# Spare tiles of a mixture-of-experts list get output rows of their own, and a register wait is carried by another instruction

**Profiler page.** One profiled execution on the slowest core, in us unless ns is written; L12 is line 12 of the kernel. 1 busy time (PEld: TensorE's weight loads), 2 busy tenths in 40 slices (PEclk: granted clock), 3 DMA queues, 4 the chain that ended last, 5 costly groups with the idle time before them and its releaser, 6 DMA issues. The chain is left out here.

```text
span 892.2 us, 13509 instructions
## 1 busy us (share of the span) xinstructions
PE 705.4 (79%) x3713; PEld 540.7 (61%) x3713; DVE 605.2 (68%) x1615; ACT 448.3 (50%) x967; POOL 547.2 (61%) x418
## 2 busy tenths in 40 slices
PE   1688798788699899989979998999948645757780
PEld 0346566567568678766867686777837534545560
DVE  2649968989988998999899889986633421313130
ACT  2574675575676686656666674675423111212120
POOL 1225333745646678787878786787784765456564
PEclk9988797798698899999999997999977786979795
DMA  5000001111124525642564435446556767567552
GB/s 162 0 1 0 1 25 36 48 53 56 48 61 138 146 64 123 179 119 36 132 161 119 93 91 136 110 107 154 139 124 160 180 139 176 123 122 161 117 96 21
DMA packets 80504, 88.30 MB, mean 99 GB/s; under 512 B 7360, under 2 KB 66928, under 8 KB 80432
## 3 DMA queue, kind: packets, MB, share of 16 engines
q1 hardware_dynamic: 53760, 60.83, 24.0%
q0 software_dynamic: 26672, 26.62, 16.6%
HBM read 54.49 MB, written 32.93 MB: 98 GB/s over the span
## 5 line engine op out<-in xcount | busy, mean ns | idle before, releaser
L446 POOL DMA_INDIRECT out<-xs x142 | 228.9, 1612 | 106.2 <-issue 51.0
L423 POOL DMA_INDIRECT rows<-payload,pos x128 | 133.7, 1045 | 46.3 <-issue 33.1
L858 DVE SCALAR_TENSOR_TENSOR xbc<-T,table,xbc 128x511 f32<-128x511 f32 (+2 forms) x192 | 141.8, 746 | 9.0 <-ACT xbc L595 4.5
L1073 DVE SCALAR_TENSOR_TENSOR xs<-FX,xs 128x128 f32<-128x128 f32 x142 | 43.0, 344 | 102.3 <-PE FX L1391 93.4
L637 ACT ACTIVATE sg<-FG,wt 128x256 f32<-128x256 f32 x142 | 59.4, 471 | 100.9 <-PE FG L1378 97.8
L1391 PE MATMUL FX<-wt,hid 128*128 128x128 f32 x568 | 93.8, 315 | 18.3 <-DVE hid L1065 18.2
L1391 PEld LDWEIGHTS FX<-wt,hid 128*128 128x128 f32 x568 | 79.0, 215 | 28.6 <-DVE hid L1065 21.3
L1378 PE MATMUL FG<-xt,wt 128*128 128x256 f32 x284 | 84.2, 424 | 14.8 <-DMA wt<-in_wt 14.3
L1065 DVE SCALAR_TENSOR_TENSOR hid<-FV,wt,sg 128x256 f32<-128x256 f32 x142 | 61.9, 477 | 47.4 <-ACT sg L637 29.0
L1378 PE MATMUL FV<-xt,wt 128*128 128x256 f32 x284 | 84.4, 425 | 11.6 <-DVE hid L1065 11.4
L644 ACT ACTIVATE xt<-FX 128x256 f32<-128x256 f32 x71 | 27.2, 383 | 126.4 <-PE FX L1368 105.7
(11 more groups left out here) (181 smaller groups left out, 1411.6 us busy)
## 6 DMA issues: line engine op xcount, KB each, us to landing
wt<-in_wt SPq DMA_DIRECT2D x71, 386.0 KB
xs<-rows SPq DMA_DIRECT2D x71, 258.0 KB
x<-in_x SPq DMA_DIRECT2D x8, 512.0 KB, 3.8
out<-x SPq DMA_DIRECT2D x8, 512.0 KB
rows<-pad SPq DMA_DIRECT2D x9, 258.0 KB, 4.5
out<-xs POOLq DMA_INDIRECT x142
rows<-payload,pos POOLq DMA_INDIRECT x128
gate_a<-gates SPq DMA_DIRECT2D x8, 128.0 KB
```

Of the source, the lines that this page charges most:

```text
L423: pool.indirect_dma_start(d["rows"], bass.IndirectOffsetOnAxis(ap=pos[:, k, n:n + 1], axis=0), payload[:, n, :], None).then_inc(scattered, 16)
L446: pool.indirect_dma_start(d["out"], bass.IndirectOffsetOnAxis(ap=xs[:, t % XSR, c, PAY - 1:PAY].bitcast(U32), axis=0), xs[:, t % XSR, c, 0 ...
L858: last = nc.vector.scalar_tensor_tensor(out=xbc[:, t, k, tap:L], in0=T[:, k, 0:L - tap], scalar=w, in1=xbc[:, t, k, tap:L], op0=ALU.mult, ...
```

**Timings so far.**

| | before |
|---|---|
| median of three runs | 890.63 us (890.28 to 921.32) |
| the profiled execution | 894.06 us, its span 892.2 us |
| GpSimd (POOL) busy | 547.2 us, 61% |
| TensorE (PE) busy | 705.4 us, 79% |
| VectorE (DVE) busy | 605.2 us, 68% |
| `out<-xs`, line 446, 142 indirect DMAs | 228.9 us busy, 106.2 us idle just before them |

**Reference program.**

```python
def _moe(x, Wg, W1, b1, W2, b2, W3, b3):
    xt = x.reshape(-1, Hm)
    topv, topi = jax.lax.top_k(xt @ Wg.T, K)              # K = 2 of E = 8
    w = jax.nn.softmax(topv, axis=-1)
    comb = jnp.einsum('tke,tk->te', jax.nn.one_hot(topi, E, dtype=x.dtype), w)
    g = jnp.einsum('th,efh->etf', xt, W1) + b1[:, None, :]
    v = jnp.einsum('th,efh->etf', xt, W2) + b2[:, None, :]
    h = jax.nn.silu(g) * v
    eo = jnp.einsum('etf,ehf->eth', h, W3) + b3[:, None, :]
    return jnp.einsum('eth,te->th', eo, comb).reshape(Bm, Sm, Hm)
...
h = _layernorm(x) * (1 + ca) + sa
x = x + ga * mamba2(h)
h = _layernorm(x) * (1 + cb) + sb
return x + gb * _moe(h, ...)
```

**Change tried.**

`DUMP` gets two blocks of 256 rows, and a spare tile reads the one of its parity. Their rows carry numbers of two blocks of output rows of their own (`out` grows from one block behind the real rows to three). A spare tile's value in `turn_of` is now that of a tile that does not open an expert's list. The register wait was carried by a one-column `tensor_tensor` that incremented `turn_passed`, which GpSimd then waited for; now it stands ahead of a register addition, and the value of the next tile is loaded one tile ahead. The blocks are filled at the start, out of the ring `xs`.

```diff
             def load_rows(t):
...
+                if t == 0:
+                    sp_.wait_ge(dump_set, 32)
...
-                r = sp_.value_load(tile_row[0:1, t:t + 1], min_val=0, max_val=DUMP)
+                r = sp_.value_load(tile_row[0:1, t:t + 1], min_val=0, max_val=DUMP + TR)
...
-            sp_.dma_start(d["out"][NTOK:NTOK + TR, :].rearrange("(c p) m -> p c m", p=P),
-                          zero[:, :].unsqueeze(1).to_broadcast([P, 2, D])).then_inc(dump_set, 16)
-            sp_.dma_start(d["rows"][DUMP:DUMP + TR, :].rearrange("(c p) m -> p c m", p=P), pad[:, :, :]).then_inc(dump_set, 16)
+            sp_.dma_start(d["out"][NTOK:NTOK + 3 * TR, :].rearrange("(c p) m -> p c m", p=P),
+                          zero[:, :].unsqueeze(1).to_broadcast([P, 6, D])).then_inc(dump_set, 16)
+            sp_.dma_start(d["rows"][DUMP:DUMP + 2 * TR, :].rearrange("(c p) m -> p c m", p=P), dump_rows).then_inc(dump_set, 16)
...
             nc.gpsimd.memset(pad[:, :, 0:PAY - 1], 0.0)
+            nc.gpsimd.memset(dump_rows[:, :, 0:PAY - 1], 0.0)
...
             def add_out(t):
...
                     pool.wait_ge(turns_ready, 1)
-                    before_it = pool.value_load(turn_of[0:1, t - NTILES + LAST:t - NTILES + LAST + 1], min_val=32, max_val=32 * NTILES)
-                    pool.wait_ge(added[(t + 1) % 2], before_it)
-                    nc.gpsimd.tensor_tensor(out=turn_step[:, :], in0=zero[:, 0:1], in1=zero[:, 0:1], op=ALU.add).then_inc(turn_passed, 1)
-                    pool.wait_ge(turn_passed, t - NTILES + LAST)
+                    n = t - NTILES + LAST
+                    if n == 1:
+                        pool.reg_add(turn_reg[1], pool.value_load(turn_of[0:1, 1:2], min_val=0, max_val=32 * NTILES), 32)
+                    if n < LAST - 1:
+                        after_it = pool.value_load(turn_of[0:1, n + 1:n + 2], min_val=0, max_val=32 * NTILES)
+                    else:
+                        after_it = 0
+                    pool.wait_ge(added[(t + 1) % 2], turn_reg[n % 2])
+                    pool.reg_add(turn_reg[(n + 1) % 2], after_it, 32)
...
             def set_pad_rows():
+                nc.vector.tensor_copy(dump_rows[:, :, PAY - 1].bitcast(U32), part["dump_token"])
...
                 if p == NP - 1:
-                    link(nc.vector.scalar_tensor_tensor(out=seq_row[:, span], in0=begun[:, 0:n, E], scalar=float(DUMP),
-                                                        in1=seq_row[:, span], op0=ALU.mult, op1=ALU.add))
+                    link(nc.vector.tensor_tensor(out=tile_sum[:, 0:n], in0=begun[:, 0:n, E], in1=part["dump_from"], op=ALU.mult))
+                    link(nc.vector.tensor_tensor(out=seq_row[:, span], in0=seq_row[:, span], in1=tile_sum[:, 0:n], op=ALU.add))
...
                     link(nc.vector.tensor_reduce(out=tile_sum[:, 0:n], in_=tile_part[:, 0:n, :], axis=AX.X, op=ALU.add))
+                    link(nc.vector.tensor_tensor(out=tile_sum[:, 0:n], in0=tile_sum[:, 0:n], in1=begun[:, 0:n, E], op=ALU.add))
                     nc.vector.scalar_tensor_tensor(out=turn_of[:, :], in0=tile_sum[:, 0:n], scalar=-32.0, in1=part["turn"],
                                                    op0=ALU.mult, op1=ALU.add).then_inc(turns_ready, 1)
```

More of the change, by code:

```diff
@@ L54 @@
          ("wdt", NH), ("steps", KT), ("lower", (E + 1) * E), ("tile_no", NTILES), ("region", E), ("token", J),
-         ("pad", 2), ("turn", LAST), ("b3_expert", 1), ("b3_rest", 2))
+         ("pad", 2), ("turn", LAST), ("dump_from", LAST), ("dump_token", 4), ("b3_expert", 1), ("b3_rest", 2))
 NTABLE = sum(n for _, n in TABLE)
@@ L170, in program @@
         turn_of = sb("turn_of", [P, LAST], I32)
-        turn_step = sb("turn_step", [P, 1])
         tile_row = sb("tile_row", [P, NTILES], I32)
@@ L184, in program @@
         b3_rows, b3_left = xs[0:BR, XSR - 1, 0, 0:D], xs[0:BR, XSR - 1, 1, 0:D]
+        dump_rows = xs[:, 0:2, :, :].rearrange("p a c m -> p (a c) m")
         wout = mda[:, 0, 0:2, :]
@@ L222, in program @@
         hots_ready, pos_psum, pos_taken, pos_ready = sem("hots_ready"), sem("pos_psum"), sem("pos_taken"), sem("pos_ready")
-        turns_ready, turn_passed = sem("turns_ready"), sem("turn_passed")
+        turns_ready = sem("turns_ready")
         scattered, pads_ready, pads_set = sem("scattered"), sem("pads_ready"), sem("pads_set")
@@ L428, in second_weight @@
                 nc.gpsimd.tensor_copy(payload[:, :, 2 * D], wtop[:, 1, :]).then_inc(second_ready, 1)
+            turn_reg = pool.alloc_register("turn_even"), pool.alloc_register("turn_odd")
             def add_out(t):
@@ L1570 @@
         "token": np.arange(J, dtype=f32)[None, :] * P + np.arange(P, dtype=f32)[:, None],
-        "turn": to(16.0 * (np.arange(NTILES - LAST, NTILES) // 2 * 2 + 2 * (np.arange(NTILES - LAST, NTILES) % 2)), P).astype(f32),
+        "turn": to(-32.0 + 16.0 * (np.arange(NTILES - LAST, NTILES) // 2 * 2 + 2 * (np.arange(NTILES - LAST, NTILES) % 2)), P).astype(f32),
+        "dump_from": to(DUMP + np.arange(NTILES - LAST, NTILES) % 2 * TR, P).astype(f32),
+        "dump_token": (NTOK + TR + np.arange(4) * P + np.arange(P)[:, None]).astype(f32),
         "b3_expert": np.where(np.arange(P) < 3 * E, np.arange(P) // 3, -1).astype(f32)[:, None],
@@ L1591 @@
     aps["gates"] = nc.dram_tensor("gates", (B, 2 * D), F32, kind="Internal").ap()
-    aps["rows"] = nc.dram_tensor("rows", (DUMP + TR, PAY), F32, kind="Internal").ap()
-    aps["out"] = nc.dram_tensor("out", (NTOK + TR, D), F32, kind="ExternalOutput").ap()
+    aps["rows"] = nc.dram_tensor("rows", (DUMP + 2 * TR, PAY), F32, kind="Internal").ap()
+    aps["out"] = nc.dram_tensor("out", (NTOK + 3 * TR, D), F32, kind="ExternalOutput").ap()
     program(nc, aps)
```

**Outcome.** Change in run time: -1.5%.

| | before | after |
|---|---|---|
| median | 890.58 us (four runs, 890.28 to 890.63 and one of 921.32) | 878.76 us (four runs, 876.19 to 880.45) |
| the profiled execution | 894.06 us, span 892.2 us | 880.45 us, span 878.7 us |
| last tile's first add starts | 884.40 | 870.91 |

The ratio of the new time to the old is 0.9849, 95% interval 0.9809 to 0.9888: 1.5% less, about 13 us, with 10 to 17 inside the interval; the medians themselves lie 11.8 us apart. It is faster, by less than 2%.

The account below looks back on a forecast made before the run. From the 756th microsecond GpSimd's adds into the output, with their landing waits, pace the kernel. 890.6 - 9.0 - 3 + 0.5 = 879 us, or 881 with three spares; stated 879.5, range 875 to 885.

Parts of the forecast that it names:

- The main cause: Last four tiles, taken as spare: steps fall from 5.95 to 3.7 us without the neighbour's landing, saving 9.0 us.
- The number of spare tiles: End of the last list: four spare tiles save 9.0 us; if the fourth from the end is real, three save 6.7.
- That other work would not take over: Tail: Tensor and Vector work doesn't hold the tiles; the last product is written at 868.89 and used at 884.40.
- the prediction's strongest case for no gain: Tail: overlapping spare-tile adds land slower, the wait two tiles back takes the gain, start costs 2 us: 892; slower 0.02.
- The small add: The 18 steps ahead of the tail: removing it saves 0.2 us each, 3.5 us, counted as 3.
- The start: Memset of about 1.1 us at the start, half a megabyte of stores, wider table, one small vector operation: 0.5 us added.

**Why the prediction was right, with one step wrong.**

**The main cause, right.** The time fell from 890.6 to 878.8 us because the four spare tiles at the end of the last list stopped waiting for the adds of the tile before them. The prediction took 9.0 us for it: four steps of 5.95 us (two issues of 1.55 us, the landing, the way to the next issue) become four of 3.7 us (two issues and two gaps of 0.3 us). The traces show 8.96: from the start of tile 66 to that of tile 70 it took 23.82 us and now takes 14.86. With the wait put back for the spare tiles alone, everything else changed, that stretch was 23.83 us and the kernel took 888.5 us; with it put back for two of the four it was 19.22 us. Of the 9 us, 8.2 are the wait's own, by the kernel in which the spare tiles were freed but the small add stayed (15.64 us); the last 0.8 need the small add gone as well.

**The number of spare tiles, settled.** The prediction could not tell whether the first of the four was spare. It is: these inputs fill 67 of the 71 tiles, and it now starts 0.31 us behind its predecessor's second DMA, which it could not do if it had to wait for its landing.

**That other work would not take over, right.** The prediction read from the trace that TensorE's and VectorE's work did not hold the tail. It does not hold it now either, but it has come near. VectorE writes the last tile's product here in the changed kernel:

```profile
866.37 0.61 DVE L1085 SCALAR_TENSOR_TENSOR xs<-FX,xs 128x128 f32<-128x128 f32 x2 [1.46 <-PE FX L1403]
```

It is ready at 866.98 and its add starts at 870.91. The products of the four spare tiles are ready 3.1, 4.2, 2.3 and 3.9 us ahead of their adds, where the last one was 14.9 us ahead before (869.50 and 884.40). The adds of two neighbouring spare tiles in flight together did not hold the next tile up either: the wait for the tile two places back never showed. That was the prediction's strongest case for no gain, and it did not happen.

**The small add, wrong step.** The operation that carried the wait was a one-column addition on GpSimd, and the change puts a register addition in its place. The prediction took 0.2 us for it in each of 18 steps ahead of the tail (there are 17), since they follow one another, and cut the resulting 3.5 us to 3, as part would be lost where DMA traffic sets the landing. The runs show two kinds of step. Where a tile waits for nothing, the step fell from 3.91 to 3.71 us, in all three kernels with the register addition. Where a tile waits for a landing, it fell by nothing that can be seen. The clean case is a spare tile that waits, with little other traffic (19 GB/s in the kernel before from 866 us on, 117 to 144 ahead of it): six such steps with the register addition took 5.88 to 6.01 us, mean 5.94, and eight with the small add 5.87 to 6.00, mean 5.95. The chain that ended last shows why. In the kernel with the register addition and waiting spare tiles (start, us, what):

```profile
881.29 1.76 issue
883.05 0.04 POOLq L454
883.09 0.71 issue
883.80 1.55 POOL out L456
```

and in the kernel with the same waits and the small add:

```profile
875.52 1.72 issue
877.29 0.20 POOL turn_step L444
877.49 0.58 issue
878.07 1.55 POOL out L450
```

The first recorded piece behind the wait starts 0.75 us (0.04 + 0.71) ahead of the first issue in one, and 0.78 us (0.20 + 0.58) in the other. The way from a passed wait to the first issue is some 0.75 us long in both, and the small add ran inside it. In a step without a wait that way lies behind the DMAs still being issued: in the changed kernel the last tile's last wait is passed at 867.05, and its add starts at 870.91. There the small add stuck out: in the kernel with spare tiles freed and the small add kept it was over 0.22 us behind the DMA before it, and the next DMA came 0.28 us later still. So the term was 8 steps of 0.2 us, 1.6 us, and not 3. The measured stretch from tile 49 to 66 went from 99.12 to 97.06 us. The three kernels with the register addition take 97.7 us there in the mean and the three with the small add 99.3, which agrees with 1.6, but with the same instructions the waiting steps differ by more than that from one execution to the next (96.41 to 99.63 us in the three with the register addition).

**The start, small as forecast, not resolved.** The prediction charged 0.5 us for the memset, the stores and the extra operation. The kernel with these alone ran at 0.9997 of the time before, 0.9966 to 1.0028, so no run resolves the half microsecond. The memset took 0.99 us, where 1.1 was estimated, and was over at 3.6 us; but for one more memset of 0.23 us, GpSimd had no other computation to do until 17.6.

**The sum.** The prediction had 9.0 + 3 - 0.5, for 879. With the small add at its measured size it is 9.0 + 1.6 - 0.5 = 10.1 us, for 880.5. The median was 878.8, 11.8 us below that before, and the ratio gives 13 us with an interval from 10 to 17. That the forecast of 879.5 lies nearer to the median than 880.5 is luck: it got there by the term that was too large. The two parts run separately gave 0.9909 (the freed wait) and 0.9960 (the cheaper carrier), together 1.3%, 11.7 us. The 2 to 3 us by which the measured gain is above 10.1 are no more than executions of one kernel differ by, and no run shows a cause for them.

**What to carry to other kernels.**

A tile that does nothing still costs a full step if it takes part in an ordering that exists for the sake of real data. So look at the padding at the end of a list: give it targets of its own, so that it needs no order, before making the ordering cheaper. And before counting an instruction saved in every turn of a loop, split the turns into those that wait and those that do not: behind a wait it may run inside a latency that stays.

**What the runs showed of the hardware.**

- After the last recorded piece of a passed wait the first indirect DMA of GpSimd started 0.75 to 0.8 us later, with or without a one-column operation in between; from the landing itself it was 0.85 us in the kernel in which two of the four spare tiles wait. Two issues without a wait stand 0.30 us apart.
- The adds into device memory landed 1.6 to 1.8 us after the end of their issue once most other transfers were over: nothing is recorded for 1.76 and 1.72 us in the chains above, and the kernel in which two of the four spare tiles wait has its landings in the chain that ended last (`860.49 3.20 DMA out<-xs`), 3.20 us from the start of the issue and 1.65 from its end. While weights and rows were still being loaded, the wait for the landing was up to 3.9 us in the kernel before. The Trainium skill, "DMA: Bandwidth & Descriptors", in the section "Anatomy of one DMA — SWDGE (gpsimd) path", puts a fixed cost of about 2.0 us on a whole DMA of this kind and says that most of it is the target memory confirming its last write. The whole DMA took 3.20 us here, more than that; the 1.65 us behind its issue would leave room for such a confirmation, but which part of them it is, no run here shows.
- The rows of a DMA in GpSimd's timeline end long before the data have landed. The Trainium skill, "Perfetto Trace Analysis", section "DMA Instruction — SWDGE (GPSIMD)", says that the recorded end is that of writing the descriptors. This agrees with the rows here: 1.55 us each, and a tile that waits for the landing starts only 2.5 to 2.6 us after that end.
- The same kernel's executions differed more than the earlier ones had let expect: 890.28 to 890.63 in three of four, and 883.43 to 896.60 us in 31 of 33 later ones. A difference of 2 us between two medians says nothing here, while the steps of 3.71 and 3.91 us are told apart in a single trace.
